# A decoder on eight cores: one-chunk attention with its own TensorE order, a block walk without fillers, router scores one a step, and a variance in two passes

## The diff under test

Stage 1: ScalarE squares the centred values once and not twice; VectorE adds the two halves of 128 features, splits the sum, and the variance takes two matmuls instead of four; the layer's own product `fc` goes ahead of it. Stage 2: the router scores of chunks 0 to 3 come one a step from the last step of the next to last chunk on, that of chunk 4 takes the place of fillers at the end, and those of 5 and 6 come behind the last norm's matmuls. Stage 4: the walk loses its fillers. Stage 5: there are two pairs of score banks, four buffers of exponentials, two of transposed ones, two output banks, and TensorE, ScalarE and VectorE get orders of their own; VectorE does the four subtractions first and then the four scalings; GpSimd alone splits the weights, both parts. The diff, cut to its core:

```diff
@@ -344,8 +345,7 @@
                     pe.wait_ge((sq_low, sq_high)[part], n + 1)
-                    for m in range(2):
-                        mm = pe.matmul(var_ps[:], ones_r[:], sq_parts[part][:, m], start=(part == 1 and m == 0), stop=(part == 0 and m == 1))
+                    mm = pe.matmul(var_ps[:], ones_r[:], sq_parts[part][:], start=(part == 1), stop=(part == 0))
                 mm.then_inc(var_ready, 1)
...
@@ -411,10 +411,10 @@
                     output_variance(n - 1)
-                variance(n)
                 if n == 0:
...
                 fc(n)
+                variance(n)
                 if n + 1 == LAST:
...
@@ -464,7 +464,6 @@
                 act.wait_ge(c_ready, n + 1)
-                act.activation(sq_parts[1][:], c[:], ACT.Square).then_inc(sq_high, 1)
                 act.activation(sq[:], c[:], ACT.Square).then_inc(sq_ready, 1)
...
@@ -523,7 +522,11 @@
                 dve.wait_ge(sq_ready, n + 1)
-                split_low(dve, sq_parts[0][:], sq[:], sq_parts[1][:]).then_inc(sq_low, 1)
+                dve.tensor_tensor(sq[:, 0], sq[:, 0], sq[:, 1], ALU.add).then_inc(sq_summed, 1)
+                dve.wait_ge(sq_summed, n + 1)
+                dve.tensor_copy(sq_parts[1][:], sq[:, 0]).then_inc(sq_high, 1)
+                dve.wait_ge(sq_high, n + 1)
+                split_low(dve, sq_parts[0][:], sq[:, 0], sq_parts[1][:]).then_inc(sq_low, 1)
                 if later:
...
@@ -785,8 +788,8 @@
         Q = keys.Q if early_q else sb("Q", [P, 2, BC, S], F32R)
-        E = sb("E", [P, 2, H, S])
-        PT = sb("PT", [P, H // 2, P])
+        E = sb("E", [P, 2 if chunk_count > 1 else BC // 2, H, S])
+        PT = sb("PT", [P, min(2, 3 - BUFS), H // 2, P])
         top = sb("top", [P, 2, H])
...
@@ -795,8 +798,22 @@
         ot_ps = ps("ot_ps")
-        z0 = ps("z0")
-        z1 = router.ps if router else ps("z1")
+        if chunk_count > 1:
+            z0, z1 = ps("z0"), router.ps if router else ps("z1")
+        else:
+            z = ps("z", (P, 2, W))
+            z0, z1 = z[:, 0], z[:, 1]
+        def score_bank(pr):
+            return s_ps if chunk_count > 1 or pr % 2 == 0 else z
+        def turned_bank(pr):
+            return t_ps if chunk_count > 1 or pr < BC // 2 - 1 else z
+        def out_bank(pr):
+            return o_ps if chunk_count > 1 or pr % 2 == 0 else ot_ps
...
@@ -877,6 +895,7 @@
                 for k in range(len(coming.split_names) * coming.PIECES):
+                    coming.split_high(pool.tensor_copy, pool, k)
                     coming.split_low(pool, k)
...
@@ -890,8 +909,11 @@
                     pe.wait_ge(first_spread, 2 * pr + 2)
-                if inside(n, -1) or pr:
+                if LAST and (inside(n, -1) or pr):
                     pe.wait_ge(e_ready, n * PAIRS + pr)
+                elif not LAST and pr > 1:
+                    pe.wait_ge(e_ready, pr - 1)
+                s_ps = score_bank(pr)
                 for b in range(2):
...
@@ -906,32 +928,30 @@
             def transposes(pr, n):
-                if chunk_count == 1:
-                    keep_warm(pe, g, z1[:], 5)
                 pe.wait_ge(exp_ready, n * PAIRS + pr + 1)
-                if inside(n, -1) or pr:
+                if LAST and (inside(n, -1) or pr) or 0 < pr < PAIRS - 1:
                     pe.wait_ge(pt_copied, (n * PAIRS + pr) * 2)
+                t_ps = turned_bank(pr)
                 for half in range(2):
...
                         mm = pe.transpose(t_ps[:, half, c * P:(c + 1) * P],
-                                          E[:, pr % 2, half * 8 + 2 * c:half * 8 + 2 * c + 2, :], ident[:])
+                                          E[:, pr % E.shape[1], half * 8 + 2 * c:half * 8 + 2 * c + 2, :], ident[:])
                     mm.then_inc(pt_ready, 1)
             def weigh(pr, n, u):
-                if chunk_count == 1:
-                    keep_warm(pe, g, z1[:], 3)
                 pe.wait_ge(pt_copied, (n * PAIRS + pr) * 2 + 2)
...
                     pe.wait_ge(keys.v_whole_copied, 4 * n + 4)
-                if not LAST and pr == 2:
-                    pe.wait_ge(v_copied[1], 4)
-                if inside(n, -1) or pr:
+                if LAST and (inside(n, -1) or pr):
                     pe.wait_ge(o_scaled, n * PAIRS + pr)
+                elif not LAST and pr > 1:
+                    pe.wait_ge(o_scaled, pr - 1)
+                o_ps = out_bank(pr)
                 for hp in range(H // 2):
...
                         a, c = divmod(left, 2)
-                        mm = pe.matmul(o_ps[b * S:(b + 1) * S, hp * 2 * DV:(hp + 1) * 2 * DV], PT[:, tile * 4 + b * 2 + c, a * S:(a + 1) * S],
+                        mm = pe.matmul(o_ps[b * S:(b + 1) * S, hp * 2 * DV:(hp + 1) * 2 * DV], PT[:, pr % PT.shape[1], tile * 4 + b * 2 + c, a * S:(a + 1) * S],
                                        Vbd[:, u, 2 * pr + b, hp], start=True, stop=True)
...
@@ -982,14 +1000,13 @@
                     norm.variance(pe, n - 1)
-                if pr >= 2 and router and n == LAST:
-                    if pr == 2:
+                if router and (n == LAST and pr or n == LAST - 1 and pr == 3):
+                    m = pr if n == LAST else 0
+                    if m == 0:
                         pe.wait_ge(router.placed, 1)
                         pe.wait_ge(q_copied, LAST + 1)
-                        pe.wait_ge(norm.x_ready, norm.count(LAST - 2))
-                    for m in range(3):
-                        router.score(pe, g, (pr - 2) * 3 + m)
+                    pe.wait_ge(norm.x_ready, norm.count(m))
+                    router.score(pe, g, m)
...
@@ -1012,24 +1029,50 @@
                 keys.project_out(pe, g["centre"], z0[:])
+                scores(0, 0, 0)
+                keep_warm(pe, g, o_ps[:], 8)
+                scores(0, 1, 0)
+                chunks(body)
+                project_half(0)
             else:
...
                 pe.wait_ge(keys.out_copied, 2)
-                keep_warm(pe, g, o_ps[:], 8)
-            scores(0, 0, 0)
-            keep_warm(pe, g, o_ps[:], 8 if LAST else 2)
-            scores(0, 1, 0)
-            chunks(body)
-            project_half(0)
+                keys.project_v(pe, ot_ps, 1, 0)
+                keep_warm(pe, g, o_ps[:], 6)
+                scores(0, 0, 0)
+                scores(0, 1, 0)
+                keep_warm(pe, g, o_ps[:], 2)
+                scores(0, 2, 0)
+                transposes(0, 0)
+                scores(0, 3, 0)
+                weigh(0, 0, 0)
+                transposes(1, 0)
+                pe.wait_ge(v_copied[1], 4)
+                keep_warm(pe, g, ot_ps[:], 4)
+                transposes(2, 0)
+                weigh(1, 0, 0)
+                transposes(3, 0)
+                turn(0, 0)
+                weigh(2, 0, 0)
+                turn(1, 0)
+                weigh(3, 0, 0)
+                project_half(0)
+                turn(2, 0)
             turn(PAIRS - 1, LAST)
+            keep_warm(pe, g, o_ps[:], 2 if router else 4)
+            project_half(1)
+            if router:
+                router.score(pe, g, 4)
+                keep_warm(pe, g, o_ps[:], 2)
+            else:
+                keep_warm(pe, g, o_ps[:], 4)
+            norm.last_tensor(pe, LAST)
             if router:
                 pe.wait_ge(norm.x_ready, norm.count(LAST - 1))
-                router.score(pe, g, LAST - 1)
-            keep_warm(pe, g, o_ps[:], 4)
-            project_half(1)
-            keep_warm(pe, g, o_ps[:], 4)
-            norm.last_tensor(pe, LAST)
-            keep_warm(pe, g, o_ps[:], 7)
+                for m in range(5, LAST):
+                    router.score(pe, g, m)
+            else:
+                keep_warm(pe, g, o_ps[:], 7)
...
@@ -1048,11 +1091,23 @@
                 act.wait_ge(ot_ready, LAST * PAIRS + (half + 1) * PAIRS // 2)
-                act.activation(OT[:, half * HW:(half + 1) * HW], (ot_ps[:], later_ot)[half][:, 0:HW], ACT.Identity, bias=bias[:, 2:3]).then_inc(ot_copied, 1)
+                act.activation(OT[:, half * HW:(half + 1) * HW], (first_ot[:, 0:HW], later_ot[:, 0:HW])[half], ACT.Identity, bias=bias[:, 2:3]).then_inc(ot_copied, 1)
...
                 act.wait_ge(e_ready, n * PAIRS + pr + 1)
-                act.activation(E[:, pr % 2], E[:, pr % 2], ACT.Exp, scale=DH ** -0.5).then_inc(exp_ready, 1)
+                e = pr % E.shape[1]
+                act.activation(E[:, e], E[:, e], ACT.Exp, scale=DH ** -0.5).then_inc(exp_ready, 1)
+            def copy_turned(pr, n):
+                pair = n * PAIRS + pr
+                t_ps = turned_bank(pr)
+                for half in range(2):
+                    act.wait_ge(pt_ready, pair * 2 + half + 1)
+                    if half == 0 and LAST and (inside(n, -1) or pr):
+                        act.wait_ge(o_ready, pair)
+                    elif half == 0 and not LAST and pr > 1:
+                        act.wait_ge(o_ready, pr - 1)
```

(59 more changed lines are left out.)

## The program it belongs to

```python
x = _layernorm(x + _L0_attn_ref(x, ...))          # stage 1: convolution, gate, norm over 256, MLP
x = _layernorm(x + _L0_xattn_ref(ctx_1024, ctx_1024, x, ...))   # stage 2: cross attention, 16 heads
x = _layernorm(x + _L0_ffn_ref(x, ...))           # stage 3: each expert chooses tokens
x = _layernorm(x + _L1_attn_ref(x, ...))          # stage 4: path attention
x = _layernorm(x + _L1_xattn_ref(x, ctx_1024, ctx_1024, mask, ...))  # stage 5: masked cross attention
x = _layernorm(x + _L1_ffn_ref(x, ...))           # stage 6: experts, two of eight a token
# in stage 1:  hn = _layernorm(conv(h) * silu(gate), ln_g, ln_b)
# in stage 3:  scores = (x_flat @ Wg.T).T;  top_vals, token_idx = top_k(scores, capacity)
# in stages 2 and 5, for each of 64 sequences of 64 tokens and 16 heads of 8:
#   weights = softmax(qh @ kh.T / sqrt(8));  attn = weights @ vh;  out = attn @ wo + bo
```

## Where the time went without the edit

| | us |
|---|---|
| time before, median of 3 runs (596.5 to 598.88) | 596.95 |
| the profiled execution's own time | 597.65 |
| its span on its slowest core (core 5) | 595.6 |
| TensorE busy | 548.5 (92%) |
| VectorE busy | 379.3 (64%) |
| ScalarE busy | 327.8 (55%) |
| GpSimd busy | 221.0 (37%) |

### Its profile

How to read it: one execution, slowest core, us unless ns; L and a number is a source line. 1 busy time by engine, 2 the same in 40 slices (tenths; PEclk the granted TensorE clock), 3 DMA queues, 4 the chain that set the end, 5 groups by cost and what they waited for, 6 DMA issues and landing times. The chain is left out here.

```text
span 595.6 us, 11573 instructions; the slowest of 8 cores (586.3 to 595.6 us)
## 1 busy us (share of the span) xinstructions
PE 548.5 (92%) x4671; PEld 389.8 (65%) x4671; DVE 379.3 (64%) x705; ACT 327.8 (55%) x538; POOL 221.0 (37%) x218
## 2 busy tenths in 40 slices
PE   4899999997999999998999888898999997988996
PEld 2677777755777777776666553555578874655774
DVE  1545555569778887874487847999766522515554
ACT  3167777687777877775456338000034516656665
POOL 1435766816414333300055253131542100653553
PEclk9899999999999999999999999999999999989999
DMA  8920000001232222200000005000000000200000
GB/s 213 297 83 0 2 1 1 0 1 36 65 63 48 46 42 41 37 2 1 2 0 2 0 23 193 1 0 1 1 2 3 2 3 4 89 2 1 0 2 18
DMA packets 9732, 19.77 MB, mean 33 GB/s; under 512 B 4112, under 2 KB 5904, under 8 KB 8784
## 3 DMA queue, kind: packets, MB, share of 16 engines
q1 hardware_dynamic: 9680, 19.04, 12.0%
HBM read 15.11 MB, written 0.26 MB: 26 GB/s over the span
## 5 line engine op out<-in xcount | busy, mean ns | idle before, releaser
L1130 DVE TENSOR_REDUCE s_top<-s_s_ps 128x16 f32<-128x1024 f32 x36 | 44.1, 1225 | 28.2 <-PE s_s_ps L900 19.7
L727 POOL CAST s_Qbd<-s_Q 32x512 fp32r<-32x512 f32 x56 | 34.0, 607 | 70.0 <-ACT s_Q L685 67.1
L1055 ACT ACTIVATE s_E<-s_E 128x1024 f32<-128x1024 f32 x36 | 38.1, 1058 | 26.5 <-DVE s_E L1132 26.3
L934 PEld LDWEIGHTS s_o_ps<-s_Vbd,s_PT 128*64 128x64 f32 x1152 | 36.5, 138 | 16.1 <-issue 8.8
L1132 DVE TENSOR_TENSOR s_E<-s_s_ps,s_top 128x1024 f32<-128x1024 f32 x36 | 44.1, 1225 | 1.2
L1374 POOL TENSOR_TENSOR s_h<-s_u,s_a 128x512 f32<-128x512 f32 x16 | 20.2, 1285 | 60.2 <-PE s_up_ps L1269 44.6
L900 PE MATMUL s_s_ps<-s_Kbd,s_Qbd 64*128 64x256 f32 x432 | 36.2, 299 | 6.8 <-DVE s_E L1132 4.5
L2442 ACT ACTIVATE s_share<-s_E 128x128 f32<-128x128 f32 (+7 forms) x8 | 5.5, 693 | 66.3 <-DVE s_E L2570 66.3
L1088 ACT COPY s_PT<-s_t_ps 128x512 f32<-128x512 f32 x72 | 38.2, 584 | 6.2 <-PE s_t_ps L916 6.0
L934 PE MATMUL s_o_ps<-s_Vbd,s_PT 128*64 128x18 f32 x1152 | 40.1, 212 | 1.6 <-ACT s_PT L1088 1.6
L916 PE MATMUL s_t_ps<-ident,s_E 128*128 128x128 f32 x288 | 39.1, 279 | 0.0
(11 more groups left out here) (485 smaller groups left out, 1439.0 us busy)
## 6 DMA issues: line engine op xcount, KB each, us to landing
s_Kbd<-s_K SPq DMA_DIRECT2D x112, 32.0 KB
s_C<-in_ctxT SPq DMA_DIRECT2D x9, 256.0 KB, 2.8
others<-in_xT SPq DMA_DIRECT2D x1, 1792.0 KB, 13.8
s_raw_experts<-in_s_gate SPq DMA_DIRECT2D x1, 1280.0 KB, 9.1
s_raw_experts<-in_s_up SPq DMA_DIRECT2D x1, 1280.0 KB, 11.7
s_raw_experts<-in_s_down SPq DMA_DIRECT2D x1, 1280.0 KB, 5.6
s_w_down<-in_s_down SPq DMA_DIRECT2D x1, 1024.0 KB, 11.9
s_raw_experts<-in_s_gate SPq DMA_DIRECT2D x1, 1024.0 KB, 14.0
```

Of the source, the lines that this page charges most:

```text
L727: pool.tensor_copy(Qbd[rows, part, :, i % 2], Q[rows, part].bitcast(F32)).then_inc(placed, 1)
L934: mm = pe.matmul(o_ps[b * S:(b + 1) * S, hp * 2 * DV:(hp + 1) * 2 * DV], PT[:, tile * 4 + b * 2 + c, a * S:(a + 1) * S], Vbd[:, u, 2 * pr ...
L1055: act.activation(E[:, pr % 2], E[:, pr % 2], ACT.Exp, scale=DH ** -0.5).then_inc(exp_ready, 1)
L1130: dve.tensor_reduce(top[:, e], s, AX_X, ALU.max).then_inc(top_ready, 1)
```

## On the chip

New time over old: 0.9885, so faster.

The changed kernel takes 588.74 us (median of 4 executions, 588.37 to 595.21) against 596.9 us before: ratio 0.9885, 95% interval 0.9843 to 0.9926. By the medians it is faster by 8.2 us, by the ratio by 6.9 us (4.4 to 9.4), where 23.5 us were forecast: a gain clear of its interval, but small. The profiled execution took 588.37 us; its slowest core, core 6, has a span of 586.3 us. Some executions of every kernel are disturbed, with cores of one half of the chip at a lower clock: the medians of the runs further down can contain such executions, the ratios leave them out.

A forecast was written before the change was run, and what follows sets the result against it. The prediction took TensorE to bound all four places. Its terms, -3.5 (stage 1), -3 (stage 2), -7.5 (stage 4) and -9.5 (stage 5), summed to -23.5 us, giving 573.5 us, range 567 to 582.

The forecast's parts named there:

- TensorE bounds all four places.: Stages 1, 2, 4 and 5: TensorE is the limit, busy 13.70 of 13.70 us in a stage 1 step.
- Stage 1, variance in two matmuls: -3.5 us.: Stage 1: two of four matmuls go, saving 0.45 us a step over eight steps, -3.5 us.
- VectorE's chain: Stage 1: VectorE's longer work takes about 2.3 us for 1.53, but starts 1 us earlier.
- Stage 2, router scores one a step: -3 us.: Stage 2: two late steps each lose about 1.75 us of TensorE's queue, two earlier gain under 1; -3 us.
- Stage 4, no fillers: -7.5 us.: Stage 4's walk: transposes stop waiting for fillers, 8.6 us in sum; taken as -7.5 us.
- the sentence that the walk stays densely busy without fillers: Stage 4's walk: TensorE stays densely busy without fillers, so a clock loss was given little chance.
- The prediction's strongest rival: Without fillers TensorE's clock halves, the walk and stages behind double for a while, about 602 us; given little, slower 0.03.
- Stage 5, second pair of score banks: -10.5 us.: Stage 5: VectorE's shifts run back to back, last weighing ends near 517 instead of 527.6; -10.5 us.
- Stage 5's end, GpSimd last: +1 us.: Stage 5's end: GpSimd ends near 526, about with attention, the barrier waits for both; -9.5 taken instead of -10.5 us.

The follow-up runs named there:

- the four later kernels: Changed kernel with walk fillers back: all (583.05 us), blocks 1 to 3 (580.54), blocks 3 to 7 (583.58), blocks 1 to 3 plus GpSimd's zero fills (578.09).

## Afterwards

### Why the prediction was wrong

The main cause: without its fillers, the walk over blocks in stage 4 ran at half of TensorE's clock. The forecast was that the walk would fall from 43.9 to about 36.4 us, because the transposes would no longer stand behind four fillers of 0.87 us. It took 46.4 us on the middle core and 53.9 on the slowest, with a granted clock of 0.50 over the 28 us from 439 to 467. With all fillers of the walk put back and the rest of the change kept, the kernel took 583.05 us at a clock of 1.00 in the walk, ratio 0.9767 against 0.9885 for the change, so that part cost 7.0 us (give or take 3.6). With the fillers of the walk taken out of the kernel before and nothing else changed, that kernel became slower by 1.2%, ratio 1.0122 (1.0055 to 1.0189), or 7.3 us. Its walk took 45.6 us on the middle core for 43.9; its two slowest cores lost the clock once more behind the walk, 29.5 us for 23.4, and no run ties that second loss to the fillers.

Point by point:

- **"TensorE bounds all four places."** Right for stages 1 and 2 and for the walk: every term that took work from TensorE's queue was paid, except where the clock changed. Not so in stage 5: there TensorE was busy 11.31 of 15.00 us and waited 2.13 us for VectorE before its second scores, a wait that is gone after the change.
- **Stage 1, variance in two matmuls: -3.5 us.** Right, where the clock stayed full. The middle core fell by 1.9 us only (97.4 to 95.5), because four cores of eight ran 3.4 to 6.8 us at half clock near the stage's start, where one did before. Among the cores without that loss the middle fell from 97.2 to 94.3 us, and with this same stage 1 in the four later kernels to between 93.5 and 93.9. The loss is not the change's doing as far as is known: four of eight cores have it too in the kernel before without its walk's fillers, whose stage 1 is the old one. VectorE's chain was forecast at 2.3 us and took 3.75 us in three of the eight steps, beside GpSimd's splits, and 1.9 us in four; TensorE's weight loads waited 0.7 us for it over the whole stage (core 6).
- **Stage 2, router scores one a step: -3 us.** Right way, too small: 157.6 to 153.4 us, -4.2.
- **Stage 4, no fillers: -7.5 us.** Wrong, +2.5 us on the middle core and about +8 on the slowest. The count of the queue was right: with fillers only in blocks 1 to 3, blocks 4 to 7 need 4.9 us each at full clock and the walk 40.6 us. What failed is the sentence that the walk stays densely busy without fillers and so keeps its clock. It was densely busy, 17.00 of 17.00 us from 450 to 467 on core 6, at a clock of 0.50. The prediction's strongest rival, that TensorE's clock falls to its half level without fillers, named this mechanism and had its chance set too low; its time, about 602 us, was too high, as the other parts kept their gains.
- **Stage 5, second pair of score banks: -10.5 us.** Right in size: 28.4 to 19.0 us on every core, -9.4, and the last weighing ends at 517.4 on core 6, near 517 as forecast. The stage also got new orders of work, lost fillers and handed ScalarE's splits to GpSimd; no run separates these from the second pair of banks.
- **Stage 5's end, GpSimd last: +1 us.** The mechanism was right, GpSimd ended at 525.45 and attention at 524.06, but the term was mis-sized: +2.5 us (66.6 to 69.1). The barrier wait of 1.4 us came with two more losses. VectorE's last step took 1.79 us for 0.76 beside GpSimd's split. And behind 3.41 us of idle time TensorE ran at half clock for 3.4 us, 6.8 on one core, so that stage 6 took 60.0 to 60.7 us from its first product on in place of 58.9. With GpSimd's last four pieces replaced by fills with zeros, all three went and the stretch took 65.6 us.

The terms as measured on the middle core are -1.9, -4.2, +2.5, -9.4 and +2.5, together -10.5 us; the middle of the cores' spans fell by 12.4 us (590.9 to 578.5), the rest lies in small shifts between these stretches. The metric is the slowest core, though, and that is now the one whose walk was longest: it fell only from 595.6 to 586.3. A change that makes the cores unequal is paid at its worst core.

What the kernel would do with no filler in the walk at full clock was never seen over a whole walk. Two estimates bound it. With only the late fillers gone the walk was 3.3 us shorter (43.9 to 40.6), with only the early ones 3.5 us (to 40.4), 6.8 us in sum. And on the cores of the changed kernel each us at half clock made the walk 0.44 us longer (41.7 us with 13.3 of it, 53.9 with 41.0), which leaves 35.8 us with none, 8.1 us less than before. The forecast of 7.5 us lies between, so by these estimates the clock accounts for the whole miss in the walk.

Two places of the Trainium skill bear on this. "TensorE: Matmul & The Clock Gate" (HAM oscillation) puts the rule for keeping the clock as having no idle gap of some length on TensorE. By that rule the walk would have kept it, as the profile shows TensorE busy for 17.00 of 17.00 us at a clock of 0.50; here the measurement decides against it. "SBUF — State Buffer" (two separate sides) says that a VectorE operation with two SBUF inputs and a GpSimd operation that reads SBUF exclude each other for a whole instruction. VectorE's subtraction, 1.57 us beside GpSimd's split and 0.69 at the shortest, agrees.

### What to carry to other kernels

A filler matmul that sits on the critical path has a price, here 0.87 us for four, and a yield that only shows when it is gone: before removing it, ask what clock the work around it will be granted, not whether TensorE will still be busy. Remove fillers one group at a time: here either group could go, for 1.5 to 3.6 us less in the walk on nearly every core (in the whole time that gain is not clear of the noise), while both together cost 7.0 us. And where work is moved to an engine that is then last at a barrier, add to the wait what the waiting does: neighbours slowed beside it, and a start at half clock.

### What the runs showed of the hardware

- A busy TensorE is no promise of a full clock. Products on 64 by 64 tiles with 8 to 56 columns, 64 in 2.05 us, ran without a gap and were granted 1.00 over blocks 4 to 7 in one kernel (blocks 1 to 3 with fillers) and 0.50 for 28 us in another (without any fillers in the walk).
- The level is kept or lost differently by cores that run the same program: the walk without fillers took 41.7 us on one core and 53.9 on another in the same execution.
- At half clock these small products take 1.8 times as long, 3.6 us for 2.05, and the transposes 1.9 times, 1.97 for 1.04. Over the whole walk a us at half clock cost 0.44 us.
- Not explained: why either group of fillers is enough, why some cores lose the clock behind the walk in most of the kernels (29.5 us for 23.4), and why some lose it for 3.4 to 6.8 us at the start of stage 1.
